# A state-space stage with a ring of five state buffers, a head by tiles, and other places for loads, sums and stores

## The edit

The ring gets five buffers in place of four, and GpSimd multiplies a quad by C three inputs later instead of two. In the head, the parameters have semaphores by group, the x and delta projections of the first batch use four PSUM banks of the decays, and convolution, SiLU, softplus, stores and loads go tile by tile; the loads of C stand behind the first chunk's loads; the z gates of the first batch and the norm of the second stand among the first halves of the loop. Inside the loop, TensorE's work for other batches stands one quad earlier, the gate one half later and the addition of the output two halves later; for the next batch, the first chunk's loads stand ahead of the stores of its second pair of tiles. Semaphores are renamed accordingly.

```diff
@@ -159,7 +159,7 @@
     NJ = P // 32
     NG4 = NS // NJ
     CB = P // 32
-    RING = 4
+    RING = 5
@@ -212,14 +212,22 @@
...
-        N_PARAMS = 8 + NJ
+        N_PARAMS = 2 + NJ
+
+        def xbank(b, t):
+
+            return mbank[t % 2] if b else banks[4 + t]
+
+        def dbank(b, t):
+            return mbank[DBANK[t]] if b else banks[4 + t]
@@ -281,29 +293,29 @@
...
+                sp.dma_start(w_in[:, :, :], prm["W_inT"].rearrange("(k p) n -> p k n", p=P)).then_inc(S["w_in_loaded"], 16)
+                sp.dma_start(conv_w[:, :, :], prm["conv_w"].rearrange("(t p) k -> p t k", p=P)).then_inc(S["conv_loaded"], 16)
+                sp.dma_start(conv_b[:, :], prm["conv_bT"]).then_inc(S["conv_loaded"], 16)
+                for dst, src in ((w_x[:, :, :], prm["W_xT"].rearrange("(k p) n -> p k n", p=P)), (w_dt[:, :], prm["W_dtT"]),
+                                 (b_dt[:, :], prm["b_dtT"])):
+                    sp.dma_start(dst, src).then_inc(S["proj_loaded"], 16)
...
                 load_x(1)
                 store_bc(0)
-                load_bc(0)
+                sp.wait_ge(S["bc_stored"], 16)
+                load_replicated(0, 0)
                 for t in range(DT):
                     store_delta(0, t)
-                for t in range(DT):
                     store_dx(0, t)
-                load_chunk(0, 0)
-                load_chunk(0, 1)
+                    if t < 2:
+                        load_chunk(0, t)
+                    if t == 0:
+                        load_replicated(0, 1)
@@ -316,12 +328,14 @@
                     if b + 1 < B:
                         store_bc(b + 1)
                         load_bc(b + 1)
-                        for t in range(DT):
-                            store_delta(b + 1, t)
-                        for t in range(DT):
-                            store_dx(b + 1, t)
-                            if t < 2:
-                                load_chunk(b + 1, t)
+                        for pair in ((0, 1), (2, 3)):
+                            for t in pair:
+                                store_delta(b + 1, t)
+                            for t in pair:
+                                store_dx(b + 1, t)
+                            if pair[0] == 0:
+                                load_chunk(b + 1, 0)
+                        load_chunk(b + 1, 1)
@@ -343,13 +357,15 @@
...
                 def times_c(k):
                     b, dt, g, s = half(k)
                     pool.wait_ge(S["scan_done"], k + 1)
+                    if k % 32 == 1:
+                        pool.wait_ge(S[f"c_loaded{b % 2}"], 64 * (b // 2 + 1))
@@ -361,14 +377,14 @@
...
                 for q in range(NQ):
                     input_quad(q)
-                    if q >= 2:
-                        for k in (2 * q - 4, 2 * q - 3):
+                    if q >= 3:
+                        for k in (2 * q - 6, 2 * q - 5):
                             if by_pool(k):
                                 times_c(k)
                     if q // QPB + 1 < B and q % QPB in (14, 15):
                         for t in (0, 1) if q % QPB == 14 else (2, 3):
                             delta_x(q // QPB + 1, t)
-                for k in range(NK - 4, NK):
+                for k in range(NK - 6, NK):
                     if by_pool(k):
                         times_c(k)
@@ -394,11 +410,19 @@
...
                 def last_tap(b, t):
                     act.wait_ge(S["xp_psum"], DT * b + t + 1)
-                    nc.scalar.copy(xpad[t % 2][:, KC - 1:], mbank[t % 2][:, :])
-                    nc.scalar.activation(mbank[t % 2][:, :], mbank[t % 2][:, :], ACT.Identity, bias=conv_b[:, t:t + 1],
+                    if b == 0 and t >= 2:
+                        act.wait_ge(S["conv_done"], t - 1)
+                    bank = xbank(b, t)
+                    nc.scalar.copy(xpad[t % 2][:, KC - 1:], bank[:, :])
+                    nc.scalar.activation(bank[:, :], bank[:, :], ACT.Identity, bias=conv_b[:, t:t + 1],
                                          scale=conv_w[:, t, KC - 1:KC]).then_inc(S["xp_read"], 1)
 
                 def conv_silu(b):
+                    if b == 0:
+                        for t in range(DT):
+                            act.wait_ge(S["conv_done"], t + 1)
+                            nc.scalar.activation(xc[0][:, t, :], xc[0][:, t, :], ACT.Silu).then_inc(S["xc_ready"], 1)
+                        return
@@ -436,6 +460,8 @@
...
+                    if k < 2:
+                        act.wait_ge(S["delta_ready"], DT)
@@ -450,30 +476,33 @@
...
+                xt_copies(0)
+                act.wait_ge(S["pads_zero"], 3)
+                act.wait_ge(S["conv_loaded"], 16 * 2)
+                for t in range(DT):
+                    last_tap(0, t)
+                conv_silu(0)
+                nc.scalar.preload_act_table_set("natural_log_exp_and_others")
+                copy_dbc(0)
+                act.wait_ge(S["proj_loaded"], 16 * 3)
+                for t in range(DT):
+                    softplus_parts(0, (t,))
                 act.wait_ge(S["params_loaded"], 16 * N_PARAMS)
                 for j in range(NJ):
                     rows = slice(32 * j, 32 * j + 32)
                     nc.scalar.activation(a_neg[rows, :, :], a_log[rows, :, j:NS:NJ], ACT.Exp).then_inc(S["a_exp"], 1)
-                act.wait_ge(S["pads_zero"], 3)
-                xt_copies(0)
-                for t in range(DT):
-                    last_tap(0, t)
-                conv_silu(0)
-                for t in range(2):
-                    z_silu(0, t)
-                nc.scalar.preload_act_table_set("natural_log_exp_and_others")
-                copy_dbc(0)
-                softplus_parts(0, (0, 1))
-                softplus_parts(0, (2, 3))
-                for t in (2, 3):
-                    z_silu(0, t)
-                nc.scalar.preload_act_table_set("natural_log_exp_and_others")
-                norm_root(1)
-                norm_apply(1)
                 act.wait_ge(S["a_ready"], 1)
                 for k in range(NK):
                     half_decay(k)
                     n, i = k // 32 + 1, k % 32
+                    if k == 1:
+                        norm_root(1)
+                    if k in (2, 4):
+                        for t in (0, 1) if k == 2 else (2, 3):
+                            z_silu(0, t)
+                        nc.scalar.preload_act_table_set("natural_log_exp_and_others")
+                    if k == 5:
+                        norm_apply(1)
@@ -565,37 +594,40 @@
...
                 norm_statistics(0)
                 norm_shift(0)
-                dve.wait_ge(S["a_exp"], NJ)
-                nc.vector.tensor_scalar(a_neg[:, :, :], a_neg[:, :, :], -1.0, None, ALU.mult).then_inc(S["a_ready"], 1)
+                nc.vector.tensor_reduce(sel[:, :], ident[:, :].rearrange("p (j d) -> p d j", d=32), AX_X,
+                                        ALU.add).then_inc(S["sel_ready"], 1)
+                dve.wait_ge(S["pads_zero"], 3)
+                dve.wait_ge(S["conv_loaded"], 16 * 2)
+                for t in range(DT):
+                    taps(0, (t,))
+                dve.wait_ge(S["params_loaded"], 16 * N_PARAMS)
                 for t in range(DT):
                     nc.vector.tensor_scalar(dp_diag[:, t, :], ident[:, :], dp[:, t:t + 1], None,
                                             ALU.mult).then_inc(S["dp_diag"], 1)
-                nc.vector.tensor_reduce(sel[:, :], ident[:, :].rearrange("p (j d) -> p d j", d=32), AX_X,
-                                        ALU.add).then_inc(S["sel_ready"], 1)
-                dve.wait_ge(S["pads_zero"], 3)
-                taps(0, (0, 1))
-                taps(0, (2, 3))
                 for t in range(DT):
                     softplus_sum(0, t)
+                dve.wait_ge(S["a_exp"], NJ)
+                nc.vector.tensor_scalar(a_neg[:, :, :], a_neg[:, :, :], -1.0, None, ALU.mult).then_inc(S["a_ready"], 1)
                 norm_statistics(1)
-                norm_shift(1)
                 for k in range(NK):
                     half_scan(k)
                     n, i = k // 32 + 1, k % 32
-                    if i % 8 == 3 and k >= 8:
+                    if k == 1:
+                        norm_shift(1)
+                    if i % 8 == 4 and k >= 8:
                         gate_y(k // 8 - 1)
                     if n + 1 < B:
                         if i == 20:
                             norm_statistics(n + 1)
                         if i == 25:
                             norm_shift(n + 1)
-                    if i == 7 and n >= 2:
+                    if i == 9 and n >= 2:
                         add_output(n - 2)
                     if n < B:
@@ -634,32 +666,37 @@
...
-                    else:
+                    elif b:
                         pe.wait_ge(S["conv_done"], DT * b + t - 1)
-                    project(t, mbank[t % 2], S["xp_psum"])
...
+                    elif b:
```

(85 more changed lines are left out.)

## What the kernel has to compute

```python
xz = layernorm(x) @ W_in.T                       # 256 -> 2 x 512
xc, z = split(xz, 2)
xc = silu(causal_conv(xc, taps=4) + conv_b)
dBC = xc @ W_x.T                                 # 64 + 16 + 16
delta = softplus(dBC[..., :64] @ W_dt.T + b_dt)
Bm, Cm = dBC[..., 64:80], dBC[..., 80:96]
deltaA = exp(delta[..., None] * -exp(A_log))     # 512 channels x 16 states
BX = delta[..., None] * Bm[:, :, None, :] * xc[..., None]
hs = scan over the 512 tokens: h = deltaA * h + BX
y = einsum('bldn,bln->bld', hs, Cm) + Dp * xc
x = x + (y * silu(z)) @ W_out.T
```

## The kernel as it stood

| | before |
|---|---|
| time, median of 3 runs | 2192.84 us (2190.7 to 2193.0) |
| the profiled execution's own time | 2187.78 us |
| its span in the trace | 2185.9 us |
| DVE busy over the whole span | 1489.9 us (68%) |
| POOL | 1181.2 us (54%) |
| ACT | 880.6 us (40%) |
| PE | 1224.3 us (56%) |
| first and last scan of the stage | 81.71 and 1051.44 us |
| 230 to 360 us: busy DVE, POOL, PE, ACT | 115.1, 108.5, 73.8, 69.2 of 130 us |

### One profiled run, no edit

How to read it: one execution, slowest core, us unless ns; L and a number is a source line. 1 busy time by engine, 2 the same in 40 slices (tenths; PEclk the granted TensorE clock), 3 DMA queues, 4 the chain that set the end, 5 groups by cost and what they waited for, 6 DMA issues and landing times. The chain is left out here.

```text
span 2185.9 us, 33415 instructions
## 1 busy us (share of the span) xinstructions
PE 1224.3 (56%) x13720; PEld 576.7 (26%) x13720; DVE 1489.9 (68%) x1766; ACT 880.6 (40%) x1586; POOL 1181.2 (54%) x547
## 2 busy tenths in 40 slices
PE   4364646645564655543375536565666666456655
PEld 1111212121121312120232213233444344332322
DVE  2598988989888988889651123777878787717112
ACT  4465464645556474644122205434334442012120
POOL 0688879888888979889501001434554356512100
PEclk8575777677686677765598877667777777567988
DMA  2917255282716446280489951011221122119997
GB/s 70 224 34 174 57 135 126 73 188 50 182 30 162 98 102 149 50 199 13 122 348 382 397 197 40 20 41 50 70 59 32 50 60 60 41 49 374 335 383 297
DMA packets 195622, 301.84 MB, mean 138 GB/s; under 512 B 84176, under 2 KB 126672, under 8 KB 179088
## 3 DMA queue, kind: packets, MB, share of 16 engines
q1 hardware_dynamic: 192240, 297.29, 45.9%
q0 software_dynamic: 2304, 2.37, 0.5%
q10 hardware_dynamic: 928, 0.07, 0.0%
HBM read 257.21 MB, written 42.47 MB: 137 GB/s over the span
## 5 line engine op out<-in xcount | busy, mean ns | idle before, releaser
L347 POOL TENSOR_TENSOR state<-dx_rep,b_rep 128x2048 f32<-128x2048 f32 x128 | 577.7, 4523 | 64.8 <-issue 47.5
L562 DVE TENSOR_TENSOR_SCAN psum<-psum,state 128x1024 f32<-128x1024 f32 x160 | 365.9, 2287 | 59.0 <-POOL state L347 37.3
L692 PE MATMUL psum<-state,sel 128*32 128x512 f32 x1024 | 192.5, 840 | 347.1 <-POOL state L354 338.5
L446 ACT ACTIVATE psum<-delta_rep,a_neg 128x511 f32<-128x511 f32 x512 | 331.1, 684 | 67.0 <-DVE state L562 66.8
L354 POOL TENSOR_TENSOR state<-state,c_rep 128x1024 f32<-128x1024 f32 x96 | 225.6, 2350 | 89.7 <-DVE state L562 89.6
L562 DVE TENSOR_TENSOR_SCAN state<-psum,state 128x1024 f32<-128x1024 f32 x96 | 218.7, 2278 | 18.3 <-ACT psum L446 18.3
L628 PE MATMUL psum<-xt,w_in 128*128 128x512 f32 x256 | 171.8, 832 | 58.8 <-DVE x_conv L531 37.0
L569 DVE TENSOR_TENSOR state<-psum,c_rep 128x1024 f32<-128x1024 f32 x160 | 195.8, 1224 | 5.5
L818 POOL DMA_DIRECT2D moe_b<-in_w x64 | 33.0, 522 | 254.0 <-DVE moe_xt L969 253.4
L443 ACT COPY psum<-zeros 128x2 f32<-128x2 f32 x160 | 26.3, 164 | 338.4 <-DVE state L569 338.3
L1529 DVE SCALAR_TENSOR_TENSOR conv_qkv<-xpad_qkv,conv_w_qkv,conv_qkv 128x512 f32<-128x512 f32 x144 | 118.1, 885 | 47.9 <-ACT conv_qkv L1422 47.9
(11 more groups left out here) (208 smaller groups left out, 2518.6 us busy)
## 6 DMA issues: line engine op xcount, KB each, us to landing
moe_w_set<-in_w SPq DMA_DIRECT2D x32, 4096.0 KB, 36.1
delta_rep<-delta_scratch SPq DMA_DIRECT2D x128, 256.0 KB, 4.6
dx_rep<-dx_scratch SPq DMA_DIRECT2D x128, 256.0 KB, 7.4
b_rep<-bc_scratch SPq DMA_DIRECT2D x32, 256.0 KB, 4.8
c_rep<-bc_scratch SPq DMA_DIRECT2D x32, 256.0 KB, 7.6
delta_scratch<-delta SPq DMA_DIRECT2D x32, 256.0 KB, 2.0
dx_scratch<-delta_x SPq DMA_DIRECT2D x32, 256.0 KB, 8.0
moe_x<-x_after SPq DMA_DIRECT2D x16, 512.0 KB, 11.1
```

The lines of the kernel that those rows point to most:

```text
L347: nc.gpsimd.tensor_tensor(ring[q % RING][:, :, :], dx_rep[u % CHUNKS][:, :, :], free_bcast(b_rep[q // QPB % 2][:, g, :], 1, CB), ALU.mult) ...
L446: ins = nc.scalar.activation(dec[:, i, 1:], delta_rep[u % CHUNKS][:, c, 1:], ACT.Exp, scale=a_neg[:, dt * CB + c, g:g + 1])
L562: nc.vector.tensor_tensor_scan(bx if by_pool(k) else flat, flat, bx, 0.0, ALU.mult, ALU.add).then_inc(S["scan_done"], 1)
L692: ins = nc.tensor.matmul(bank[32 * c:32 * c + 32, :], sel[:, :], ring[q % RING][:, c, :], start=False, stop=(g == NG4 - 1), skip_group_che ...
```

## Expected

VectorE sets the pace once the scans run, a serial head before the first scan. Head 27, less 3 moved into the loop, plus 48 of loop waits: 72 us off 2192.8, predicted 2121 us, range 2096 to 2146.

## On the chip

The kernel now needs 2.3% less time.

The changed kernel takes 2141.77 us (median; 2137.2 to 2147.41) beside 2192.92 us of the kernel before: a ratio of 0.9769, 95% interval 0.9741 to 0.9798. That lies within the range given, 21 us above the likeliest value.

A forecast was written before the change was run, and what follows sets the result against it.

The forecast's parts named there:

- The loop behind its first batch: 48 us forecast: State-space loop: VectorE's waits for GpSimd's inputs and for the output projection shrink, counted as 48 us in the sum.
- both waits would go: Loop: most of VectorE's 26.7 us for GpSimd and some 28 us for the output projection are removed.
- count 45 to 50 of 55 us: Loop: of 55 us of VectorE's waits 45 to 50 are saved, since some waits come back elsewhere.
- that move as part of the gain: Loop: output projection one quad earlier and read two half-scans later should remove some 28 us of VectorE's wait.
- a fifth buffer and an earlier first chunk together: Batch starts in the loop: both should remove most of VectorE's 26.7 us of waits for GpSimd's inputs.
- The head: 27 us forecast: Serial head before the first scan: first scan near 54 to 55 us, 27 us saved, all on the path.
- The chain: Head: projection's copy, softplus, stores and loads tile by tile, first chunk's loads, first state input, then first scan.
- not 30: Head: the copy of the projection comes at about 30 us, by the durations of the old rows.
- where I had put 8.5: Head: from the projection's copy at about 30 us to the first chunk's loads issued at about 38.5 us.
- the 11.6 taken over: Head: the first chunk's loads take 11.6 us again, as in the kernel before.
- Moved into the loop: 3 us forecast: First scans: two table loads and the z gates moved in among them give back perhaps 3 us.
- The way to slower: Batch boundaries: later summing and gating hold TensorE and buffers, some 5 us in seven, head wins nothing: 2228 us; slower 0.04.

## Review

### Why the prediction was right in direction and 21 us too far

**The main cause.** The kernel became faster because the shorter head lets the first scan start at 61.4 us in place of 81.7, and because VectorE, which sets the pace of the state-space stage behind it, waits less: its waits for GpSimd at the batch boundaries (26.7 us) and for the output projection inside the loop (27.8 us) are gone, and 19.2 us of a new wait came in. With everything in the loop put back and only the head new the kernel took 2177.85 us, 0.9930 of the kernel before or 15 us less; the loop's parts bring the other 36, down to 2141.77. Loop and head together are 50.8 us to the last scan, 20.4 of them from the head, less 5.3 given back in batch 0, and 35.8 from the seven other batches.

**The loop behind its first batch: 48 us forecast, 35.8 measured.** That both waits would go was right: 26.7 us for GpSimd's inputs and 27.8 for the output projection. The step that failed was to count 45 to 50 of 55 us and allow a few for waits that come back. 19.2 us came back in one place, ahead of the taps of the convolution (the waits for ScalarE's decays gave some 6 the other way: 40.0 us before, 38.6 after with 4.5 of the gates in it). The change also moved the addition of the output from after half 7 to after half 9. The addition frees the two PSUM banks for the next x projections, and VectorE reaches the taps one half later, while projection, copy and last tap take from 336.06 to 341.10 us. The prediction had counted that move as part of the gain. With the addition alone put back after half 7 the kernel took 2125.64 us, 16 less than the changed one (16.9 from the first scan to the last), and the addition waited 0.2 us: the later place had not been needed against the old wait. That is within 5 us of the 2121 forecast, in part by luck: there the seven batches gained 52.7 us for the 48 forecast, and the head 23.5 for 27.

**A second, smaller loss in the loop** was not in the sum: VectorE's tiny product of mean and rstd (128x4) rose from 1.1 to 9.4 us in eight batches, 3 of it in batch 0. It stands still until the GpSimd instruction that runs when it comes up has ended, once from 521.22 us for 4.51 us; 0.03 us ahead of GpSimd's instruction, at 401.62 us, it took 0.14. With the product on ScalarE the kernel took 2135.92 us and the loop was 6 us shorter in the trace; the times alone, 2135.92 and 2141.77 us, are not clear of each other.

**Ring and order.** The prediction credited a fifth buffer and an earlier first chunk together, which was right, and neither suffices. With four buffers the kernel took 2165.92 us, with the old order of stores and loads 2163.0: either one undone gives back 21 to 24 us (26.5 and 32.8 from the first scan to the last in the traces). In the second case GpSimd arrives earlier at the boundary and sits there 11.4 us for the chunk, against 6.8 in the kernel before (47.5 us in seven) and 2.7 in the changed one.

**The head: 27 us forecast, 20.4 measured.** The chain was right (projection, its copy, softplus and stores, the first chunk's loads, the first input, the first scan), its terms were too short. The copy of the projection that gives delta, B and C came at 34.04 us, not 30. Three of these four us go with TensorE's clock. The windows of the same eight matmuls, before and after (us, busy time and count by engine, granted clock, DMA share, GB/s):

```profile
44.65:48.25 3.60, 3.60 (x9) 1.14 (x7) 0.00 (x0) 1.88 (x2) 0.00 (x0) 1.00 0.00 0
```

```profile
27.37:34.01 6.64, 6.64 (x8) 2.06 (x8) 1.82 (x6) 2.81 (x4) 0.00 (x0) 0.55 0.00 0
```

I took their 3.60 us over, which TensorE ran at the upper level (2.4 GHz, granted 1.00); the changed kernel runs them at a granted 0.55, most of it at the lower level (1.2 GHz), in 6.64 us. TensorE had stood idle for 3.62 us before them; in the kernel before, its work ran into them without a gap. The size differs by execution: in four other runs with this head the eight took 5.34 to 6.59 us after 3.62 to 4.35 us of idle time, the shortest after the longest pause, so the pause's length alone does not give the cost; the copy came at 31.7 to 33.9 us and the first scan 21.1 to 23.5 us earlier than before. The copy was late against 30 in all of them. Then the path from the copy to the first chunk's loads took 10.4 us where I had put 8.5: the first store of delta times x was issued at 40.45 us and the loads, which wait for its landing, at 44.40 (that the loads of B just ahead slowed it was not tried). The loads themselves took 12.4 us against the 11.6 taken over; in the four other runs it was 11.4 to 11.8.

**Moved into the loop: 3 us forecast, 5.3 measured.** The sum had two table loads and the z gates there. Four table loads of 1.28 us each stand with the gates among the first halves; they make VectorE wait 0.82 and 3.64 us for ScalarE, and the product of the second batch's norm, which used to run before GpSimd began, took 3.17 us instead of 0.16. That is 7.5 us; batch 0 became 5.3 longer.

**The way to slower** that was named, one quad's delay of sums and gates holding up buffers, did not come: GpSimd waits 91.1 us for the sums, yet VectorE waits for no input after the first.

### What to carry to other kernels

When a wait is removed, follow the buffer that it freed: the bank that the addition gives back was the start of the next chain, and moving the addition two halves later cost 16 us against a wait that stays away without that move. The longer ring helped here only with data that came early enough at the boundary for its lead, so price ring and load order as one part. Before adding up durations of rows moved to another place, look at what the engine does just before them there, its granted clock above all.

### What the runs showed of the hardware that was not expected

A VectorE instruction on 128x4 elements with both inputs in SBUF took 0.14 us when GpSimd was idle and up to 4.51 us behind a GpSimd instruction that had started 0.03 us earlier. In three batches it started 0.03 to 0.04 us ahead of GpSimd's instruction and took 0.14 us, so two orders of the same work a few hundredths of a microsecond apart differ by 4.4 us on VectorE. The profile books this as busy time, not as a wait. Scans and taps, with one tensor input in PSUM, kept their 2.28 and 0.75 us beside the same GpSimd work.

In the run with four buffers that stall took 28.6 us and taking it away gained nothing (2165.92 and 2167.36 us), since VectorE then waited for GpSimd (14 us more) and for ScalarE (14 us more) instead: a stall that hides another wait looks like the cause until it is removed.
